# Attention products on 32-row by 32-column tiles, read straight from VectorE's transposes

## The edit

The four transfers for each pair, the cleared array `p_t` and its clearing are gone. The attention product is now 32 matmuls for each pair in place of 8: each takes 32 rows of V by 32 columns of weights, and 32 columns of the transposed probabilities as they lie in `p_c`; the four row groups j write to four banks, and ScalarE's copy gathers them. The attention product so takes four banks, and the other products share the remaining ones: one bank of scores in place of two, V and K in the halves of one bank. TensorE's loop has a depth of 7 in place of 9, ScalarE's 7 in place of 8, VectorE's 13 in place of 14, GpSimd's 2 in place of 3. The operations of VectorE's body are the same, in a new order: the mean and variance, the logits and the choice of the expert of one pair lie in the same body, with the softmax steps between them. The count now follows the choice by the start of the next body, and the attention product also waits for the counted places of an earlier pair.

```diff
-        k_x, _, p_t = parts(early, (3, 2, 2 * P), (3, 2, 2 * P), (3, 4, 2 * HM, 32))
+        k_x, = parts(early, (3, 2, 2 * P))
...
-                return bank[1 + n % 2]
+                return bank[(n + 1) % 2]
...
-            VR, QB, KB, WO, AV, RB = (bank[k] for k in (0, 1, 2, 4, 5, 7))
-            SB = bank[3], bank[6]
+            QB, VR, KB, SB, WO, RB = bank[0], bank[1][:, 0:256], bank[1][:, 256:512], bank[2], bank[3], bank[7][:, 256:512]
+            AV = wide[:, :].rearrange("p (j n) -> p j n", j=4)
             WOW = D + E
 
-            def scores(p):
-
-                return SB[p % 2][:, 0:2 * HM * 16].rearrange("p (g k) -> p g k", k=16)
+            def scores():
+
+                return SB[:, 0:2 * HM * 16].rearrange("p (g k) -> p g k", k=16)
...
-                def body(i, s, has, lap):
-                    c = i % 3
-                    if i == 0:
-                        sp.wait_ge(p_cleared, n + 1)
-                    sp.wait_ge(g["p_c"], o + i + 1)
-                    after(sp, g["att"], o + i - 2)
-                    for q in range(4):
-                        rows_q = slice(32 * q, 32 * q + 32)
-                        sp.dma_start(p_t[rows_q, c, q, :, :], p_c[rows_q, c, :].rearrange("p (g k) -> p g k", k=32))\
-                            .then_inc(p_in[c], 16)
-                    if i >= 2:
-                        load_y(i - 2)
-                pipeline(sp, PAIRS, 1, 1, body, PAIRS)
-                for p in (PAIRS - 2, PAIRS - 1):
+                if n == 0:
+                    sp.wait_ge(hat_kept, N_A + HATS_RAMP)
+                for p in range(PAIRS):
                     load_y(p)
...
                                          stop=True).then_inc(g["qq"], 1)
-                        after(pe, g["v"], o + p)
+                        pe.wait_ge(g["k"], o + p + 1)
...
-                    if has(8):
-                        p, c = i - 8, (i - 8) % 3
-                        if i == PAIRS + 7:
...
                         pe.wait_ge(g["hot"], o + p + 1)
-                        after(pe, g["placed"], o + p)
+                        pe.wait_ge(g["att_t"], o + min(i - 3, PAIRS))
...
-                    if has(5):
-                        p = i - 5
+                    if has(4):
+                        p = i - 4
                         pe.wait_ge(g["att_t"], o + p + 1)
                         after(pe, g["wo_kept"], o + p)
...
                         pe.wait_ge(g["q"], o + p + 1)
-                        pe.wait_ge(g["k"], o + p + 1)
-                        after(pe, g["centred"], o + p - 1)
-                        groups = scores(p).rearrange("p (t a h) k -> p t h a k", t=2, h=2)
+                        after(pe, g["centred"], o + p)
+                        groups = scores().rearrange("p (t a h) k -> p t h a k", t=2, h=2)
...
-                    if has(4):
-                        p, c = i - 4, (i - 4) % 3
-                        pe.wait_ge(p_in[c], uses(p, 3, 64))
+                    if has(3):
+                        p, c = i - 3, (i - 3) % 3
+                        pe.wait_ge(g["p_c"], o + p + 1)
                         pe.wait_ge(g["v"], o + p + 1)
+                        if has(6):
+                            pe.wait_ge(g["placed"], o + i - 5)
                         after(pe, g["att_t"], o + p)
+                        blocks = p_c[:, c, :].rearrange("p (g s q) -> p g s q", g=2 * HM, s=2)
                         for t in range(2):
                             for h in range(HM):
-                                last = nc.tensor.matmul(AV[DM * h:DM * (h + 1), t * P:(t + 1) * P],
-                                                        v_m[:, p % 6, t, DM * h:DM * (h + 1)], p_t[:, c, :, 4 * t + 2 * (h // 2):4 * t + 2 * (h // 2) + 2,
-                                                            16 * (h % 2):16 * (h % 2) + 16],
-                                                        start=True, stop=True)
+                                for j in range(4):
+                                    keys = slice(32 * j, 32 * j + 32)
+                                    last = nc.tensor.matmul(AV[DM * h:DM * (h + 1), j, 32 * t:32 * t + 32],
+                                                            v_m[keys, p % 6, t, DM * h:DM * (h + 1)],
+                                                            blocks[keys, 4 * t + 2 * (h // 2):4 * t + 2 * (h // 2) + 2, h % 2, :],
+                                                            start=True, stop=True)
                         last.then_inc(g["att"], 1)
...
-                pipeline(pe, PAIRS, 9, 1, body, PAIRS)
-                pe.wait_ge(g["centred"], o + PAIRS)
+                pipeline(pe, PAIRS, 7, 1, body, PAIRS)
...
-                    if has(6):
-                        p = i - 6
+                    if has(5):
+                        p = i - 5
                         act.wait_ge(g["att"], o + p + 1)
+                        if n == 1 and p < 3:
+                            act.wait_ge(y_stored[p], 2 * stores(p))
                         after(act, g["wo"], o + p - 2)
-                        nc.scalar.activation(att_t[:, p % 3, :], AV[:, 0:256], ACT.Copy).then_inc(g["att_t"], 1)
+                        nc.scalar.activation(att_t[:, p % 3, :].rearrange("p (t j q) -> p j t q", t=2, j=4),
+                                             AV[:, :, 0:64].rearrange("p j (t q) -> p j t q", t=2), ACT.Copy).then_inc(g["att_t"], 1)
...
-                pipeline(act, PAIRS, 8, 1, body, PAIRS)
-                hat_copies(act, *hats_between(n, PAIRS + 6))
+                pipeline(act, PAIRS, 7, 1, body, PAIRS)
...
-                pipeline(dve, PAIRS, 14, 1, body, PAIRS)
+                pipeline(dve, PAIRS, 13, 1, body, PAIRS)
...
-                pipeline(pool, PAIRS, 3, 1, body, PAIRS)
+                pipeline(pool, PAIRS, 2, 1, body, PAIRS)
...
+                        if n == 0 and isinstance(i, int) and i == 0:
+                            pe.wait_ge(hat_kept, N_F)
```

More of the change, by code:

```diff
@@ L405, in build @@
         hat_kept = sem("hat_kept")
-        k_cleared, p_cleared = sem("k_cleared"), sem("p_cleared")
+        k_cleared = sem("k_cleared")
         guarded = sem("guarded")
@@ L1010, in _ @@
                 times_row(y_out[0][:, p % 3, :, :], xout[:, p % 4, :, :], b2f, ALU.add).then_inc(g["y3"], 1)
-            pool.wait_ge(hat_kept, N_A + 4)
-            nc.gpsimd.memset(p_t[:, :, :, :], 0.0).then_inc(p_cleared, 1)
             pool.wait_ge(z_turned, PAIRS)
@@ L1051, in build @@
         y_in = [sem(f"m_y_in{k}") for k in range(PAYS)]
-        p_in = [sem(f"m_p_in{k}") for k in range(3)]
         sorted_ = [sem(f"m_sorted{k}") for k in range(PAYS)]
@@ L1056, in build @@
         LAST = (PAIRS - 1) % 3
-        def clear_p(dve):
-            nc.vector.memset(p_t[:, :, :, :], 0.0).then_inc(p_cleared, 1)
         def own_half(c):
@@ L1253, in body @@
                         last.then_inc(g["vv"], 1)
-                    if has(8):
-                        p, c = i - 8, (i - 8) % 3
-                        if i == PAIRS + 7:
-                            spin(pe, AV, 3)
-                        elif i >= PAIRS + 5:
-                            spin(pe, AV, 3 if n else 1)
+                    if has(6):
+                        p, c = i - 6, (i - 6) % 3
+                        if i == PAIRS + 5:
+                            spin(pe, bank[5], 2)
+                        elif i == PAIRS + 4:
+                            spin(pe, bank[5], 3 if n else 1)
                         elif i > PAIRS and n:
-                            spin(pe, KB, 2)
+                            spin(pe, bank[0], 2)
                         pe.wait_ge(g["hot"], o + p + 1)
-                        after(pe, g["placed"], o + p)
+                        pe.wait_ge(g["att_t"], o + min(i - 3, PAIRS))
                         if p == K_SEEN:
@@ L1279, in body @@
                     if has(0):
-                        after(pe, g["k"], o + i)
-                        nc.tensor.matmul(KB[:, 0:256], wf_qkv[:, D:2 * D], turned_rows(n, 2 * i, 2), start=True,
+                        after(pe, g["v"], o + i)
+                        nc.tensor.matmul(KB, wf_qkv[:, D:2 * D], turned_rows(n, 2 * i, 2), start=True,
                                          stop=True).then_inc(g["kk"], 1)
@@ L1344, in body @@
                         after(act, g["att"], o + p - 5)
-                        nc.scalar.activation(v_m[:, p % 6, :, :], VR[:, 0:256].rearrange("p (t n) -> p t n", t=2),
+                        nc.scalar.activation(v_m[:, p % 6, :, :], VR.rearrange("p (t n) -> p t n", t=2),
                                              ACT.Copy).then_inc(g["v"], 1)
-                    if has(6):
-                        p = i - 6
+                    if has(5):
+                        p = i - 5
                         act.wait_ge(g["wo"], o + p + 1)
@@ L1359, in body @@
                             rows_h = slice(2 * DM * h, 2 * DM * (h + 1))
```

(133 more changed lines are left out.)

## The computation

```python
def _mha(x, Wqkv, bqkv, Wo, bo):
    S, B, _ = x.shape               # 16, 256
    hd = D // H                     # 128 // 4 = 32
    qkv = x @ Wqkv.T + bqkv
    q, k, v = jnp.split(qkv, 3, axis=-1)
    to_heads = lambda t: t.reshape(S, B, H, hd).transpose(1, 2, 0, 3)
    q, k, v = (to_heads(q), to_heads(k), to_heads(v))
    scores = jnp.einsum('bhqd,bhkd->bhqk', q, k) * (1.0 / np.sqrt(hd))
    att = jax.nn.softmax(scores, axis=-1)      # 16 x 16 for each of 256 columns and 4 heads
    o = jnp.einsum('bhqk,bhkd->bhqd', att, v)
    return o.transpose(2, 0, 1, 3).reshape(S, B, D) @ Wo.T + bo
y = _layer_norm(x + _mha(x, ...), g1, be1)
idx = jnp.argmax(y @ Wg.T, axis=-1)            # one of 8 experts for each row
z = _layer_norm(y + expert_mlp(y, idx), g2, be2)
```

## Where the time went without the edit

| | |
|---|---|
| median of three runs (lowest to highest) | 624.91 us (623.77 to 626.11) |
| the profiled execution's own time | 619.09 us |
| its span | 617.4 us |
| TensorE matmul busy, share of the span | 576.8 us, 93% |
| VectorE | 451.8 us, 73% |
| ScalarE | 419.4 us, 68% |
| GpSimd | 364.6 us, 59% |
| mean granted clock of TensorE | 0.983 |
| first and last attention product of n = 0 | 164.7 and 212.7 us |
| last attention product of n = 1 | about 509.4 us |

### One profiled run, no edit

How to read it: one execution, slowest core, us unless ns; L and a number is a source line. 1 busy time by engine, 2 the same in 40 slices (tenths; PEclk the granted TensorE clock), 3 DMA queues, 4 the chain that set the end, 5 groups by cost and what they waited for, 6 DMA issues and landing times.

```text
span 617.4 us, 18580 instructions
## 1 busy us (share of the span) xinstructions
PE 576.8 (93%) x5672; PEld 502.6 (81%) x5672; DVE 451.8 (73%) x2195; ACT 419.4 (68%) x1066; POOL 364.6 (59%) x524
## 2 busy tenths in 40 slices
PE   7999999996899979999998999999989998999993
PEld 5889999983688759999995887888768876999992
DVE  2586778976489987999973555555558987898994
ACT  3477778988799737788854355545489963777881
POOL 4456678999047774788862222222204777577886
PEclk9899999998999989999999999999999999999997
DMA  5872000113134473433215000000013545333320
GB/s 138 257 273 57 2 11 18 36 36 111 37 91 141 141 239 104 127 99 98 78 39 128 11 25 20 19 19 27 27 37 91 152 135 151 97 96 92 96 78 25
DMA packets 59485, 53.36 MB, mean 86 GB/s; under 512 B 9371, under 2 KB 53828, under 8 KB 59068
## 3 DMA queue, kind: packets, MB, share of 16 engines
q1 hardware_dynamic: 52442, 35.67, 21.3%
q0 software_dynamic: 5568, 12.96, 6.2%
q10 hardware_dynamic: 1378, 3.55, 1.6%
HBM read 30.81 MB, written 19.83 MB: 82 GB/s over the span
## 4 chain that ended last, share of the span: by engine, by line
PE 58%; DVE 12%; POOL 10%; issue 9%; DMA 4%; ACT 3%; SPq 2%; DVEq 1%; ACTq 1%; POOLq 0%
POOL x_dram L1566 5%; PE wide L1812 5%; PE bank L1796 5%; PE wide L1781 5%; PE wide L653 4%; PE bank L1618 3%; PE bank L706 2%; PE wide L697 2%; PE wide L1629 2%; POOL rstd L1559 2%; PE wide L670 2%; DMA early<-late 2%; PE bank L1247 2%; PE wide L158 2%; PE bank L1819 2%
## 5 line engine op out<-in xcount | busy, mean ns | idle before, releaser
L1618 PE MATMUL bank<-zt,late 128*128 128x128 f32 x624 | 84.6, 277 | 2.6 <-DVE room_f L1687 2.5
L1519 POOL DMA_INDIRECT sorted_dram<-rows_e,pos x64 | 64.4, 1006 | 30.7 <-issue 29.8
L1618 PEld LDWEIGHTS bank<-zt,late 128*128 128x128 f32 x624 | 76.4, 192 | 4.0 <-DVE room_f L1687 4.0
L1762 POOL TENSOR_TENSOR rstd<-var_m,half_neg 128x4 f32<-128x4 f32 (+1 forms) x20 | 17.8, 888 | 93.7 <-DVE var_m L1906 93.7
L1559 POOL TENSOR_TENSOR rstd<-var_e,half_neg 128x1 f32<-128x1 f32 x78 | 53.7, 689 | 16.0 <-DVE var_e L1696 13.8
L1629 PE MATMUL wide<-late,room_f 128*128 128x128 f32 x416 | 55.1, 275 | 0.0
L1644 ACT ACTIVATE late<-we 128x512 f32 x80 | 50.4, 631 | 6.2 <-issue 2.6
L1629 PEld LDWEIGHTS wide<-late,room_f 128*128 128x128 f32 x416 | 50.6, 192 | 0.4 <-issue 0.4
L1512 POOL TENSOR_TENSOR rstd<-var_m,half_neg 128x2 f32<-128x2 f32 x32 | 23.2, 726 | 44.1 <-DVE var_m L1422 43.4
L1566 POOL DMA_INDIRECT out<-xout,dest x39 | 40.2, 1031 | 12.4 <-issue 11.9
L1566 POOL DMA_INDIRECT x_dram<-xout,dest x39 | 40.1, 1028 | 9.2 <-issue 9.2
(11 more groups left out here) (331 smaller groups left out, 1784.7 us busy)
## 6 DMA issues: line engine op xcount, KB each, us to landing
rows_e<-sorted_dram SPq DMA_DIRECT2D x78, 128.5 KB, 2.2
we<-L_ffn_W SPq DMA_DIRECT2D x16, 256.0 KB
early<-late SPq DMA_DIRECT2D x128, 32.0 KB
rows_e<-y_dram SPq DMA_DIRECT2D x32, 128.0 KB
sorted_dram<-L_attn_a_x ACTq DMA_DIRECT2D x2, 1028.0 KB
y_dram<-grams SPq DMA_DIRECT2D x16, 128.0 KB, 1.8
y_dram<-att_t SPq DMA_DIRECT2D x16, 128.0 KB, 1.8
xa<-x_dram SPq DMA_DIRECT2D x3, 640.0 KB, 6.7
```

The costliest lines, as they stand in the source:

```text
L1519: nc.gpsimd.indirect_dma_start(sorted_dram[n][:, :], bass.IndirectOffsetOnAxis(ap=pos[:, p % 3, t:t + 1], axis=0), pay[:, p % PAYS, t, :], ...
L1618: last = nc.tensor.matmul(to[:, (m % 2) * P:(m % 2 + 1) * P], we_t[:, c1, m * P:(m + 1) * P], zt[:, c1, 0, 0:P], start=True, stop=True)
```

## Forecast, written ahead of the run

TensorE bounds the steady part, 3.82 us a body; the pair's own latency bounds block ends. Gains 4.5 + 4.5 + 8.5 + 2 = 19.5 us, less 6.5 us, leave 13 us: 612 us, between 602 and 624 us.

## Timing with the edit

The kernel now needs 1.1% more time.

The changed kernel takes 631.21 us (median of four runs, 630.08 to 632.0) against 624.45 us of the kernel before beside it: a ratio of 1.011 (95% interval 1.008 to 1.014), 1.1% slower. The forecast was 612 us, between 602 and 624 us.

The account below looks back on a forecast made before the run.

Parts of the forecast that it names:

- the 13 us of the forecast: Whole kernel: net gain claimed, 19.5 us given back at the block ends less 6.5 us of added cost.
- 64 small records hold TensorE no longer than the old 16: Attention product on TensorE: 64 records of 32 columns take 0.56 us against 0.61 us, if row groups run side by side.
- the way to the other side: Attention product: without row-group overlap 2.24 us, 1.6 us more a body, ending near 657 us; slower by over 0.5% got 0.14.
- the shared banks and the tighter loop: Every body: shared banks and the closer choice and count, awaited early by VectorE, cost 0.2 us, 6.5 us over 32 bodies.
- the start of a block gives back 4.5 us: Start of each block: transpose to attention product, 5.55 us in the first, shrinks to about 1 us without the transfers.
- the second block's end gives back 8.5 us and the first's 2 us: Block ends: the second loses its transfer hop, 8.5 us; the first gains half a body from a shorter lag, 2 us.
- The 9.55 us: Second block's end: time from transpose to attention product, 499.87 to 509.42 us, taken as the transfers' hop in the chain.

## Review

### Why the prediction was wrong

The forecast was 612 us, faster; the kernel takes 631.21 us, 1.1% slower. The main cause of the outcome is the new sharing of PSUM banks, which turned copies by ScalarE into waits of TensorE in two places. With the count (the running count of each expert's rows) moved out of the attention product's banks and K given a bank of its own, and everything else of the change kept, the kernel takes 618.76 us, 0.85% faster than before (ratio 0.9915, interval 0.9886 to 0.9943). That is still 5 us gained and not the 13 us of the forecast.

- **That 64 small records hold TensorE no longer than the old 16, so that row groups overlap**: right about the overlap, not about "no loss". They hold it for 0.68 us in the middle against 0.61 us, where the prediction reckoned 2.24 us without overlap; so the way to the other side that it named, 1.6 us more a body, didn't happen. The Trainium skill, "TensorE: Matmul & The Clock Gate", section "Measured speedup vs the span model", has sixteen 32 x 32 tiles packed together at a speedup of 10.6; the trace agrees that such tiles run side by side. With half of the products left out the body stayed at 4.31 us and the time fell by 0.2 points only, so they aren't the cause of the loss. But the scores ahead of them now hold TensorE for 0.39 us in place of 0.28 us. Once both waits are gone, this shows: scores and product take 1.07 us where they took 0.89 us, and the body 3.95 us where it took 3.8 us. The two middles together stay 8.4 us longer than before, and this is a part of it.
- **That the shared banks and the tighter loop cost 0.2 us a body, 6.5 us in all**: this term failed. The middle body went from 3.8 to 4.30 us, and the two middles lost 14.6 us in the traces. The loop that the prediction had in mind, from the choice of the expert to the count, isn't the one that closes: the choice was done at 195.94 us, 0.6 us before the count began. The count shares a bank with the attention product, so it waits for ScalarE's copy of that product; the projection stands behind the count; ScalarE's copies of the projected rows and of K and two normalisations stand ahead of its next copy: 2.51 + 0.15 + 1.64 = 4.30 us. With the count in the scores' bank the body fell to 4.07 us and the time to 625.69 us.
- **That the start of a block gives back 4.5 us once the transfer is gone, as the product then waits about 1 us for the transpose and its turn**: this step failed, though the transfer was indeed on the path. K got the other half of V's bank and waited for V's copy. From the first transpose to the first product it took 6.4 and 4.5 us in the two blocks, not 1 us, for that product stands behind the fourth K in TensorE's queue. The first bodies went from about 2.3 us to 4.28 us in the first block and to about 3.35 us in the second, which ate what the transfer had cost: 12.3 to 13.4 us and 11.1 to 10.5 us from the first product of K to the first attention product. With K in a bank of its own, and Q beside V, the start took 7.8 us, 4.5 and 3.3 us less than before, and the time fell to 623.61 us. That the 4.5 us meet the forecast is partly luck: transpose to product still took 2.8 us, and about 1.2 us of the first block's gain, an estimate from the difference between the blocks, go with the clock, which was 0.83 there before (150 to 160 us) and 1.00 in this kernel.
- **That the low clock plays no part**: the prediction didn't speak of it. In the first block's start TensorE's clock fell to 1.2 GHz between 153 and 154 us both before and after the change; it was back at 157 us before, and only between 167 and 168 us after. In the profiled execution of the kernel with only the count moved, the same waits ran at a granted clock of 1.00 and the start took 10.5 us, so an estimate of the clock's part is 2.9 us of the 13.4 us. TensorE was busy for 6.43 of 10 us there (150 to 160 us) against 7.15 us in the changed kernel, so more idle time alone doesn't tell when the clock falls. Why and how often it falls there isn't settled.
- **That the second block's end gives back 8.5 us and the first's 2 us**: the first came true and more, the second failed. From the last transpose to the experts' first product both ends gave back 3.3 us (18.0 to 14.7 us and 16.3 to 13.0 us). The 9.55 us were misread as one pair's way: they run from the 14th pair's transpose to the 15th pair's product, and the last pair took 5.05 us (507.38 to 512.43 us), after the change 3.5 us (521.79 to 525.29 us). What is left is TensorE's own queue: with the products, the count, the projection and 1.06 us of products on ones in each body, these last steps take 3.52 us without any transfer, against 3.01 us before. The 0.51 us between them are those of the attention product, which held TensorE for 1.09 us there and 0.58 us before. A hop that is hidden behind another queue's steps gives back only what sticks out. This was read from the traces; no run tried the end by itself.

The Trainium skill, "PSUM — Partial Sum Buffer", section "PSUM bank collisions raise a hardware error", says that two engines on one bank in the same 32 partitions aren't held apart by the chip but raise an error, whatever columns they use. By that page the waits by bank can't simply be left out. No run here shows a collision; the cost of keeping out of one is what the runs show.

### What to carry to other kernels

When a change takes more PSUM banks for one tensor, list for each bank who writes it, who copies it, and what stands ahead of that copy in its engine's order; a wait that closes a loop through two engines in one body can set the period of the pipeline: here the body took 4.30 us, and 4.07 us with the count moved. As the two moves showed here, put together in one bank what is written together and read together (Q with V), or what is read well before the next write (the count with the scores), and keep apart what would alternate (V with K). A transfer in the chain of waits at the end of a loop is worth only what sticks out behind the other engines' steps.

### What the runs showed that was not expected

- 64 records of 32 x 32 products, in 16 row and column groups, went through TensorE in 0.68 us, 10.6 ns each, with weights loaded for every one; going on from these to 128 x 128 products shows no gap in the timeline (194.60 to 195.28, then Q at once).
- The scores' 32 records, on tiles of 128 x 32, held TensorE for 0.28 us when a product on tiles of that shape followed (182.35 to 182.63 in the kernel before), and for 0.39 us when a product on 32 x 32 tiles (198.52 to 198.91 after the change) or 128 x 128 tiles (157.87 to 158.26 before) followed. No run tried why.
- In the last bodies of a block the 64 records of the attention product took 1.09 us, with a gap of about 0.1 us for which no wait stands in the chain. The cause was not tried.
